# Cosine attention: a stage of its own with the keys on the partitions

### What does this kernel compute?

```python
def _cosine(q, k, v):
    qn = q / jnp.linalg.norm(q, axis=-1, keepdims=True)
    kn = k / jnp.linalg.norm(k, axis=-1, keepdims=True)
    logits = jnp.einsum('bne,bme->bnm', qn, kn)
    return jnp.einsum('bnm,bme->bne', jax.nn.softmax(logits, axis=-1), v)
...
outs = [fn(q[:, h], k[:, h], v[:, h]) for h, fn in enumerate(_HEAD_FNS)]
return jnp.concatenate(outs, axis=-1)
```

### Which lines change?

The cosine head leaves the stage `products`, which now runs with the dot head alone, and gets a stage of its own behind it. There the keys lie on the partitions: a unit is 128 keys by 1024 queries. ScalarE takes the exponential straight from the scores in PSUM, without a maximum, and a copy makes the high part; VectorE takes the low part and adds the unit to a running sum of 128 x 1024, and the values are the stationary operand of the product. After 32 units (one group of queries) the output and the sum over the partitions are turned by small matmuls, and VectorE divides. The diff without its allocations of semaphores, its loads and its stores:

```diff
+def cosine(nc, qT, kT, v, ident, out):
+    QW = 2 * BANK
+    QB = QW // P
+    GROUPS = TOKENS // QW
+    HALF = GROUPS // B
+    SLOTS = 3
+    RING = 4
+    AFTER = 6
+    CHUNK = 8
+    CHUNKS = TILES // CHUNK
...
+        e_sb = a.sb("e", [P, RING, QW])
+        high = a.sb("high", [P, RING, QW], F32R)
+        low = a.sb("low", [P, RING, QW], F32R)
+        sums = a.sb("sums", [P, 2, QW])
+        ones = a.sb("ones", [P, 1])
+        oT_sb = a.sb("oT", [P, QW])
+        recip = a.sb("recip", [P, 2, QB])
+        o_sb = a.sb("o", [P, 2, QB, E])
+        s_ps = a.ps("s_ps", [P, SLOTS, QW])
+        o_ps = a.ps("o_ps", [P, QW])
...
+        UNITS = GROUPS * TILES
+        def slot_of(y):
+            g, t = divmod(y, TILES)
+            return y + max(g - 1, 0) + (1 if g and t >= AFTER else 0)
+        def end_slot(g):
+            return slot_of(TILES * (g + 1) + AFTER - 1) + 1 if g + 1 < GROUPS else slot_of(UNITS - 1) + 1
+        unit_in = {slot_of(y): y for y in range(UNITS)}
+        end_in = {end_slot(g): g for g in range(GROUPS)}
+        ALL = UNITS + GROUPS
...
+        @block.tensor
+        def _(pe):
+            def scores(y, slot):
+                g, t = divmod(y, TILES)
+                if t == 0:
+                    pe.wait_ge(q_in[g % 2], 16 * (g // 2 + 1))
+                if t % CHUNK == 0:
+                    pe.wait_ge(k_in[t // CHUNK], 16 * len(k_sb) * (g // HALF + 1))
+                for w in range(0, QW, BANK):
+                    for n, sb in enumerate(k_sb):
+                        mm = pe.matmul(s_ps[:, slot, w:w + BANK], sb[:, t * P:(t + 1) * P], q_sb[:, g % 2, w:w + BANK],
+                                       start=n == 0, stop=n == len(k_sb) - 1)
+                mm.then_inc(s_ready, 1)
+            def times_v(y):
+                g, t = divmod(y, TILES)
+                if t == 0 and g:
+                    pe.wait_ge(o_copied, g)
+                if t % CHUNK == 0:
+                    pe.wait_ge(v_in[t // CHUNK], 16 * (g // HALF + 1))
+                pe.wait_ge(low_ready, y + 1)
+                for which, part in enumerate((high, low)):
+                    for w in range(0, QW, BANK):
+                        mm = pe.matmul(o_ps[:, w:w + BANK], v_sb[:, t, :], part[:, y % RING, w:w + BANK],
+                                       start=t == 0 and which == 0, stop=t == TILES - 1 and which == 1)
+                mm.then_inc(pv_done, 1)
+            def end(g, slot):
+                pe.wait_ge(o_copied, g + 1)
+                pe.wait_ge(sum_done, TILES * (g + 1))
+                for b in range(QB):
+                    at = slice(b * P, (b + 1) * P)
+                    for half in range(2):
+                        pe.matmul(s_ps[:, slot, b * P:b * P + E], oT_sb[:, at], ident[:, half * E:(half + 1) * E],
+                                  start=half == 0, stop=half == 1)
+                    mm = pe.matmul(s_ps[:, slot, b * P + E:b * P + E + 1], sums[:, g % 2, at], ones[:, :],
+                                   start=True, stop=True)
+                mm.then_inc(o_turned, 1)
+            pe.wait_ge(ones_ready, 1)
+            for x in range(ALL + SLOTS):
+                free = x - SLOTS
+                if x < ALL and free in unit_in:
+                    pe.wait_ge(exp_done, unit_in[free] + 1)
+                elif x < ALL and free in end_in:
+                    pe.wait_ge(o_done, end_in[free] + 1)
+                if x in unit_in:
+                    scores(unit_in[x], x % SLOTS)
+                elif x in end_in and x < ALL - 1:
+                    end(end_in[x], x % SLOTS)
+                if free in unit_in:
+                    times_v(unit_in[free])
+            end(GROUPS - 1, (ALL - 1) % SLOTS)
+        @block.scalar
+        def _(act):
+            def exponentiate(y):
+                act.wait_ge(s_ready, y + 1)
+                if y >= RING:
+                    act.wait_ge(low_ready, y - RING + 1)
+                act.activation(e_sb[:, y % RING, :], s_ps[:, slot_of(y) % SLOTS, :], ACT.Exp).then_inc(exp_done, 1)
+            def make_high(y):
+                act.wait_ge(exp_done, y + 1)
+                if y >= RING:
+                    act.wait_ge(pv_done, y - RING + 1)
+                act.copy(high[:, y % RING, :], e_sb[:, y % RING, :]).then_inc(high_ready, 1)
+            for y in range(UNITS + 1):
+                if y < UNITS:
+                    exponentiate(y)
+                if y:
+                    make_high(y - 1)
+        @block.vector
+        def _(dve):
+            def make_low(y):
+                dve.wait_ge(high_ready, y + 1)
+                if y >= RING:
+                    dve.wait_ge(pv_done, y - RING + 1)
+                dve.tensor_tensor(low[:, y % RING, :], e_sb[:, y % RING, :],
+                                  high.bitcast(F32)[:, y % RING, :], ALU.subtract).then_inc(low_ready, 1)
+            def add(y):
+                g, t = divmod(y, TILES)
+                to = sums[:, g % 2, :]
+                dve.wait_ge(exp_done, y + 1)
+                if t == 0:
+                    if g >= 2:
+                        dve.wait_ge(o_turned, g - 1)
+                    dve.tensor_copy(to, e_sb[:, y % RING, :]).then_inc(sum_done, 1)
+                else:
+                    dve.wait_ge(sum_done, y)
+                    dve.tensor_tensor(to, e_sb[:, y % RING, :], to, ALU.add).then_inc(sum_done, 1)
+            def take_output(g):
+                dve.wait_ge(pv_done, TILES * (g + 1))
+                if g:
+                    dve.wait_ge(o_turned, g)
+                dve.tensor_copy(oT_sb[:, :], o_ps[:, :]).then_inc(o_copied, 1)
+            def finish(g):
+                s = s_ps[:, end_slot(g) % SLOTS, :].rearrange("p (b c) -> p b c", c=P)
+                dve.wait_ge(o_turned, g + 1)
+                if g >= 2:
+                    dve.wait_ge(stored[g % 2], 16 * (g // 2))
+                dve.reciprocal(recip[:, g % 2, :].unsqueeze(2), s[:, :, E:E + 1]).then_inc(recip_ready, 1)
+                dve.wait_ge(recip_ready, g + 1)
+                dve.tensor_tensor(o_sb[:, g % 2, :, :], s[:, :, 0:E],
+                                  recip[:, g % 2, :].unsqueeze(2).broadcast_to([P, QB, E]), ALU.mult
+                                  ).then_inc(o_done, 1)
+            for y in range(UNITS + 1):
+                g, t = divmod(y, TILES)
+                if y:
+                    make_low(y - 1)
+                if y < UNITS:
+                    add(y)
+                if g and t == SLOTS:
+                    take_output(g - 1)
+                if 1 <= g < GROUPS and t == AFTER:
+                    finish(g - 1)
+            take_output(GROUPS - 1)
+            finish(GROUPS - 1)
...
     def rows(x, head, heads):
         return x[head * TOKENS:(head + heads) * TOKENS, :]
 
+    def parts_of(head, heads):
+        at = PRODUCT_HEADS.index(head)
+        return [parts[:, (at + m * PH) * TOKENS:(at + m * PH + heads) * TOKENS] for m in range(3)]
+
     def products(stage, first, heads, kind, **more):
 
-        at = PRODUCT_HEADS.index(first)
-        q, k_high, k_low = (parts[:, (at + m * PH) * TOKENS:(at + m * PH + heads) * TOKENS] for m in range(3))
-        attend1(nc, stage, heads * B, q, [k_high, k_low], rows(v, first, heads), kind, ident,
+        q, *k = parts_of(first, heads)
+        attend1(nc, stage, heads * B, q, k, rows(v, first, heads), kind, ident,
                 rows(attended, first, heads), **more)
 
-    products("products", SDP, 2, "dot")
+    products("products", SDP, 1, "dot")
+    q, *k = parts_of(COS, 1)
+    cosine(nc, q, k, rows(v, COS, 1), ident, rows(attended, COS, 1))
     attend1(nc, "l1", B, None, [], rows(v, L1, 1), "l1", ident, rows(attended, L1, 1), scores=dist)
     products("l2", L2, 1, "l2", norms=ks[:, NORM_AT:NORM_AT + 2], norm_rows=rows2[E:E + 2, :])
     route(nc, t1, attended, t["routerT"], ident, base, uT, weights)
```

More of the change, by code:

```diff
@@ L963, in _, with load_q, load_k, load_v @@
             pairs(act, body)
+def cosine(nc, qT, kT, v, ident, out):
[8 more added lines that the diff above has]
+    CHUNKS = TILES // CHUNK
+    with ExitStack() as ctx:
+        a = Place(nc, ctx, "cosine")
+        k_sb = [a.sb(f"k{n}", [P, N], F32R) for n in range(len(kT))]
+        q_sb = a.sb("q", [P, 2, QW], F32R)
+        v_sb = a.sb("v", [P, TILES, 2 * E], F32R)
+        e_sb = a.sb("e", [P, RING, QW])
[8 more added lines that the diff above has]
+        o_ps = a.ps("o_ps", [P, QW])
+        q_in = a.pair("q_in")
+        k_in = [a.sem(f"k_in{c}") for c in range(CHUNKS)]
+        v_in = [a.sem(f"v_in{c}") for c in range(CHUNKS)]
+        ones_ready = a.sem("ones_ready")
+        s_ready = a.sem("s_ready")
+        exp_done = a.sem("exp_done")
+        sum_done = a.sem("sum_done")
+        high_ready = a.sem("high_ready")
+        low_ready = a.sem("low_ready")
+        pv_done = a.sem("pv_done")
+        o_copied = a.sem("o_copied")
+        o_turned = a.sem("o_turned")
+        recip_ready = a.sem("recip_ready")
```

(51 more changed lines are left out.)

### Where does the old version spend its time?

The page is one execution under the profiler, slowest core; times in us unless marked ns, Lnnn a source line. Parts: engine busy times, 40 slices in busy tenths (PEclk is TensorE's granted clock), DMA queues, the critical chain, the costliest instruction groups (busy, mean ns, idle before and its releaser), DMA issues. The chain is left out here.

```text
span 14977.5 us, 299919 instructions
## 1 busy us (share of the span) xinstructions
PE 13826.7 (92%) x102408; PEld 12328.9 (82%) x102408; DVE 12095.3 (81%) x15582; ACT 11562.9 (77%) x13844; POOL 8207.3 (55%) x5814
## 2 busy tenths in 40 slices
PE   8999679999999999999999999999999978897599
PEld 6878459998999998999999999998888867776366
DVE  3444679999999999999999999998888889666444
ACT  3322359999999999999999999999777778897222
POOL 0000369998999999999999999996000000000100
PEclk9999789999999999999999999999999999998699
DMA  2000432232223313313322332232000044001300
GB/s 97 17 32 15 131 116 83 73 89 89 77 78 98 108 38 105 102 46 104 96 84 72 88 92 79 74 99 79 20 24 19 19 188 188 24 24 31 93 30 24
DMA packets 1143018, 1102.91 MB, mean 74 GB/s; under 512 B 101312, under 2 KB 1020032, under 8 KB 1134032
## 3 DMA queue, kind: packets, MB, share of 16 engines
q1 hardware_dynamic: 1030576, 693.09, 16.1%
q10 hardware_dynamic: 56832, 226.50, 4.4%
q0 software_dynamic: 55200, 178.83, 3.8%
HBM read 709.81 MB, written 388.43 MB: 73 GB/s over the span
## 5 line engine op out<-in xcount | busy, mean ns | idle before, releaser
L1536 ACT ACTIVATE distances_diff<-distances_aq,distances_ks 128x1024 f32<-128x1024 f32 x7680 | 8005.7, 1155 | 396.2 <-DMA distances_aq<-rows 140.3
L1482 PE MATMUL distances_d_ps<-ident,distances_diff 128*128 128x128 f32 x61440 | 7278.1, 277 | 309.6 <-ACT distances_diff L1536 294.9
L1482 PEld LDWEIGHTS distances_d_ps<-ident,distances_diff 128*128 128x128 f32 x61440 | 6778.8, 142 | 741.9 <-ACT distances_diff L1536 671.9
L1429 POOL TENSOR_TENSOR distances_p_acc<-distances_p_acc,distances_p_max 128x1024 f32<-128x1024 f32 x2048 | 4885.1, 2385 | 49.1 <-POOL distances_p_acc L1429 0.9
L1585 DVE SCALAR_TENSOR_TENSOR distances_m_ps<-distances_bq,distances_ks,distances_m_ps 128x1024 f32<-128x1024 f32 x2560 | 3282.8, 1282 | 224.8 <-DMA distances_bq<-rows 223.1
L1585 DVE SCALAR_TENSOR_TENSOR distances_m_ps<-distances_fq,distances_ks,distances_m_ps 128x1024 f32<-128x1024 f32 x2560 | 3284.6, 1283 | 2.8
L1424 POOL TENSOR_SCALAR distances_p_max<-distances_pq,distances_pks 128x1024 f32<-128x1024 f32 x2048 | 2279.7, 1119 | 0.0
L873 DVE TENSOR_TENSOR l_t<-l_t_ps,l_t 128x512 fp32r<-128x512 f32 x1024 | 690.2, 687 | 350.7 <-ACT l_t L926 347.8
L399 PE MATMUL attend_o_ps<-attend_v,attend_t 128*128 128x256 f32 x4096 | 957.4, 379 | 0.0
L926 ACT CAST products_t<-products_t_ps 128x512 fp32r<-128x512 f32 x1024 | 596.1, 583 | 441.1 <-PE products_t_ps L775 368.9
L705 POOL DMA_DIRECT2D attended<-l_o x64 | 45.6, 712 | 1615.4 <-DVE l_o L895 1568.7
(11 more groups left out here) (192 smaller groups left out, 17659.9 us busy)
## 6 DMA issues: line engine op xcount, KB each, us to landing
dist<-distances_d SPq DMA_DIRECT2D x512, 512.0 KB, 3.4
distances_d<-dist SPq DMA_DIRECT2D x256, 512.0 KB, 4.9
l_s<-dist SPq DMA_DIRECT2D x32, 4096.0 KB, 12.1
distances_aq<-rows ACTq DMA_DIRECT2D x48, 2048.0 KB, 21.7
distances_fq<-rows ACTq DMA_DIRECT2D x16, 3072.0 KB, 16.6
distances_bq<-rows ACTq DMA_DIRECT2D x16, 3072.0 KB, 25.0
distances_pq<-rows POOLq DMA_DIRECT2D x16, 2560.0 KB, 11.8
parts<-project_sT POOLq DMA_DIRECT2D x64, 576.0 KB, 4.4
```

The source lines that it names most:

```text
L1429: pool.tensor_tensor(p_acc[:, u, :], p_acc[:, u, :], p_max[:, n % 3, :], ALU.add).then_inc(sum_done, 1)
L1482: mm = pe.matmul(d_ps[:, par, t * P:(t + 1) * P], src[:, t * P:(t + 1) * P], ident[:, :], is_transpose=True, start=start and t * P % BANK ...
L1536: act.activation(diff[:, (N_SCALAR * u + n) % TURN, :], aq_sb[:, n, :], ACT.Abs, bias=ks_sb[:, u, minus_k:minus_k + 1], scale=0.5).then_in ...
```

### How fast was the old version?

| what | us |
|---|---|
| median of 3 runs | 14974.42 (14970.54 to 14975.19) |
| the profiled execution, device time | 14979.01 |
| its span in the trace | 14977.5 |
| busy, PE (TensorE) | 13826.7 (92%) |
| busy, DVE (VectorE) | 12095.3 (81%) |
| busy, ACT (ScalarE) | 11562.9 (77%) |
| busy, POOL (GpSimd) | 8207.3 (55%) |
| mean granted TensorE clock | 0.963 of full speed |

### What was expected?

TensorE was taken to bound the old stage, VectorE the new one. Units 590 us, boundaries 65, filling 25 and end 12 made about 692 us for 790, 98 us less: 14876 us, between 14830 and 14925 us.

### Faster or slower?

New time over old: 0.996, so close to no change.

The changed kernel took 14914.26 us (median of 6 runs, 14909.74 to 14920.28), the kernel before 14974.76 us (median of 6, 14970.54 to 14976.0). The ratio is 0.996, 95% interval 0.9948 to 0.9971: faster by 0.4%, some 60 us, where 98 us were forecast.

What follows compares the result with a forecast made beforehand.

Steps and rivals of the forecast that it cites:

- 98 us were forecast: Whole change: the two heads' stage of 790 us replaced by one of about 692 us, 98 us less.
- The pace of a unit: Inside a group of the new stage: VectorE's two operations set 2.3 us a unit, ScalarE close behind; 590 us for 256.
- Dropping the cosine head from the old stage: Stage `products`: removes 256 units of some 3.1 us TensorE time each, about 790 us.
- The stage of its own: New cosine stage: units, seven boundaries, filling and loading, and the end take about 692 us together.
- the filling: Start of the new stage: filling and loading cost 25 us.
- the end: End of the new stage: costs 12 us.
- The boundary: Between groups of 1024 queries: copy wait, closing block and division stall the pipeline about 9 us, seven times, 65 us.
- The closing block: End of each group: 24 small matmuls take 3 us on TensorE, of which some 2.5 us shows.
- eight took 1.00 us: Profile row used to price the closing block's 24 small matmuls at 3 us on TensorE.
- the first gap: After VectorE's output copy: it waits about 4.6 us before it can go on.
- their four terms: In the wait after the copy: value product, score product, exponential and rounding run one after the other, about 4.6 us.
- its way to a slower kernel: TensorE, less busy, gets half its clock; a unit takes 3.76 us, kernel near 15250 us; slower by over 0.2%: 0.05.

### Why was the prediction right in its direction and too high in its gain?

**The cause of the gain.** A unit of 128 x 1024 scores costs 2.27 us in the new stage. The old form, in a stage of its own, did 2712 matmuls in 400 us with TensorE busy for 388 us; at 21 matmuls a unit that is 3.10 us. Without turning the probabilities TensorE has eight wide products left, and the pace passes to VectorE with its remainder and running sum. With the running sum left out VectorE has one operation a unit in place of two; the unit fell to 1.86 us and the kernel to 0.9893 of the one before, which shows whose pace it is. Over 256 units the new form saves 256 x 0.83 = 212 us. The measured gain is 60 us because most of this is given back: 115 us at the seven boundaries between groups of queries, and 28 us for filling and ending one stage more, which is what splitting the old form in two stages cost with nothing else changed. That leaves 69 us, and the traces of the two stages show 67.

**The pace of a unit, forecast at 2.3 us set by VectorE: right.** Measured 2.27 us, its two operations without a gap, 1.14 us each.

**Dropping the cosine head from the old stage, forecast at 790 us: right.** The stage fell from 1618.4 to 823.6 us, by 794.8.

**The stage of its own, forecast at 692 us: 727.8 us.** The units took 579 us (forecast 590), the filling from the first load to the first remainder 12.5 us (25), the end 21.4 us (12). The boundaries took the other 115 us (65). That the filling was put 12 us too high and the end 9 us too low nearly cancels, which is luck. The end was too low by the same closing block as below: with a block of 8 matmuls in place of 24, which leaves out the low half of the values and the sum over the partitions, it took 12.9 us.

**The boundary, forecast at 9 us, seven times: 16.4 us. This is the step that failed**, a term of the right kind and the wrong size, 115 us in place of 65. Three things were in it.

- *The closing block was counted at 3 us and took 6.5 us*, the first 4.2 us of them at full clock. The prediction took "eight took 1.00 us" for eight matmuls. A matmul of plain float32 operands shows as two records (entries) in these traces: the 24 of a closing block are 48 records, and the eight records were four matmuls. Of the 3 us it let 2.5 us show; VectorE's second gap was 8.1 us at the boundary shown, 7.3 to 8.3 at all seven. With the block of 8 matmuls (16 records) it took 1.9 us, this gap was 1.7 us, and the kernel took 0.9928 of the one before.
- *The clock was taken as full.* It was at half for 3.7 us after the wait for the copy, and for 6.8 us from 4.2 us into the closing block on. From the first value product behind the copy to the next exponential 3.8 us passed (11355.38 to 11359.19), where inside a group at full clock it is 2.2 us (11342.28 to 11344.43); the first gap was 5.9 us where 4.6 were forecast. The 4.6 us are themselves more than their four terms, which by the prediction's rows come to 3.96 us (0.94 + 0.94 + 1.04 + 1.04). What the half clock cost behind the closing block no run prices apart from the block. The prediction had half a clock only as a lasting state, in its way to a slower kernel; it came, but for a few microseconds at each boundary.
- *A third gap of 1.0 us* was left out: the closing block keeps its score slot until the division is done, and the scores wait for it (0.8 us).

That a group's output is copied late was foreseen, with its wait, and is worth nearly as much as the block: with the copy made two units earlier the kernel took 0.9929 of the one before. It cut the first gap to 1.2 us and the stage by 37.5 us, although the clock still fell to half behind it; the shorter block alone cut the stage by 41.9 us. Both edits together cut the stage by 82.7 us, to 645.1 us, and the kernel to 0.9903 of the one before. So the order of the copy and the closing block hold 74 of the 115 us lost at the boundaries, which cost 41 us with both edits, and 8.5 us of the end. Of the 41 us some 28 are waits of VectorE that stayed, and most of the rest is its copy and its division. The remaining difference, 67 us gained in the two stages and 60 us in the kernel, lies in parts whose instructions are the same, and no run here tells it from their variation.

### What carries over to other kernels?

Where a pipeline has few slots, price what happens between its groups as carefully as the steady pace: here a serial block of 6.5 us on TensorE left VectorE, which sets the pace, waiting for 7.3 to 8.3 us at each of seven boundaries. No run varied the number of slots. Ask of each copy that frees an accumulator whether it stands in the program order as early as its data allow; here a move of one line, with the same work, took 37.5 us from the stage. Before a duration is taken from a row with a count, find out what one record is: for matmuls of plain float32 operands it was half of one, for the float32r score products (four a unit, four records) a whole one.

### What did the hardware show that was not expected?

- The granted clock fell while TensorE had work all the time: it came up at 11359.0 us, the closing block of narrow float32 matmuls began at 11361.6, and from 11365.8 the clock was 0.52, with TensorE busy 6.80 of 6.80 us on both sides of the fall. With the copy moved two units earlier, the block began at 11437.8 and the fall came at 11441.9. With the block cut to 8 matmuls (1.94 us) the clock stayed at 1.00 in it and behind it. Why it fell in the block no run here settles.
- With the copy moved, the clock was at half (0.51) behind a pause of TensorE of only 1.87 us, much as behind one of 6.44 us (0.50). With the shorter block as well, the pause was 1.89 us; the clock was still 1.00 all through it and fell at about 11440.5, 0.8 us after TensorE had begun again. The Trainium skill, "TensorE: Matmul & The Clock Gate", section "What's actually happening", describes two levels, with activity releasing the lower one. The trace agrees on the two levels: the short stretches shown here lie at 0.50 to 0.54 or at 0.97 to 1.00, but for two that hold a change from one to the other (0.78 and 0.61). That activity releases the lower level it bears out in part: the clock came up at 11359.0 us with TensorE at work, but it also fell in the closing block with TensorE busy 6.80 of 6.80 us.
